# Token levels, attention and experts on one core: a smaller first load, shares moved to GpSimd and ScalarE, and a packed bias product

**Profile.** How to read it: one execution, slowest core, us unless ns; L and a number is a source line. 1 busy time by engine, 2 the same in 40 slices (tenths; PEclk the granted TensorE clock), 3 DMA queues, 4 the chain that set the end, 5 groups by cost and what they waited for, 6 DMA issues and landing times.

```text
span 61.9 us, 980 instructions
## 1 busy us (share of the span) xinstructions
PE 37.3 (60%) x295; PEld 21.6 (35%) x295; DVE 41.3 (67%) x142; ACT 25.2 (41%) x61; POOL 7.4 (12%) x22
## 2 busy tenths in 40 slices
PE   0000015788999979999997979999857860000000
PEld 0000003555734835263792625437554630000000
DVE  2901998979978995899989899577637995000000
ACT  0343782849293306541200737390728693000000
POOL 5160497040000004000300000000000000000000
PEclk9999999999999999999999999999999999985555
DMA  0499639991000014130000079899789899989940
GB/s 0 79 290 293 206 114 384 421 378 71 5 0 0 11 45 154 48 103 0 0 0 0 5 270 385 332 377 381 277 327 360 336 381 381 386 315 382 373 187 17
DMA packets 6893, 12.50 MB, mean 202 GB/s; under 512 B 1180, under 2 KB 1508, under 8 KB 6884
## 3 DMA queue, kind: packets, MB, share of 16 engines
q1 hardware_dynamic: 6608, 12.00, 52.7%
q10 hardware_dynamic: 276, 0.39, 2.0%
HBM read 3.99 MB, written 8.40 MB: 200 GB/s over the span
## 4 chain that ended last, share of the span: by engine, by line
DVE 38%; PE 30%; DMA 8%; issue 6%; DVEq 1%
DMA emb_s<-in_emb 8%; PE ps L1095 7%; DVE stage L818 7%; PE ps L1057 6%; PE ps L1068 3%; PE ps L876 3%; DVE acc L784 2%; DVE onehot L606 2%; PE ps L982 1%; DVE p L677 1%; DVE den L671 1%; DVE scan_out L585 1%; DVE xq L594 1%; PE ps L901 1%; PE ps L1044 1%
## 5 line engine op out<-in xcount | busy, mean ns | idle before, releaser
L501 ACT ACTIVATE stage<-ps 128x512 f32<-128x512 f32 x20 | 10.5, 597 | 6.4 <-PE ps L1095 6.3
L1057 PE MATMUL ps<-ews,xT 128*128 128x512 f32 x24 | 12.8, 625 | 0.0
L818 DVE COPY stage<-ps 128x512 f32<-128x512 f32 x12 | 7.7, 685 | 3.0 <-PE ps L1095 2.9
L881 PE MATMUL ps<-ident,lev 64*128 64x64 bf16 x1 | 0.2, 209 | 8.3 <-DVE lev L589 8.3
L1095 PE MATMUL ps<-res,pick 32*128 32x256 f32 x64 | 4.3, 394 | 1.5 <-issue 0.8
L1068 PE MATMUL ps<-ews,xT 128*128 128x256 f32 x16 | 4.3, 398 | 0.0
L1057 PEld LDWEIGHTS ps<-ews,xT 128*128 128x128 f32 x24 | 3.7, 190 | 1.4 <-issue 0.8
L1095 PEld LDWEIGHTS ps<-res,pick 32*128 32x128 f32 x64 | 3.2, 191 | 2.6 <-issue 1.6
L784 DVE SCALAR_TENSOR_TENSOR acc<-ps,gate_x,acc 128x256 f32<-128x256 f32 x8 | 3.5, 477 | 0.3 <-PE ps L1057 0.3
L1095 PEld LDWEIGHTS ps<-res_part,pick 32*128 32x128 f32 x64 | 2.3, 192 | 3.4 <-ACT stage L501 1.9
L1095 PE MATMUL ps<-res_part,pick 32*128 32x256 f32 x64 | 3.0, 305 | 0.7 <-issue 0.4
(11 more groups left out here) (175 smaller groups left out, 77.8 us busy)
## 6 DMA issues: line engine op xcount, KB each, us to landing
out<-stage SPq DMA_DIRECT2D x32, 256.0 KB, 2.9
ews<-in_ew SPq DMA_DIRECT2D x4, 512.0 KB, 8.0
levB<-lev_dram SPq DMA_DIRECT2D x8, 64.0 KB, 2.0
wk_f<-in_wkT SPq DMA_DIRECT2D x1, 256.0 KB, 4.3
wv_f<-in_wvT SPq DMA_DIRECT2D x1, 256.0 KB, 5.1
wq_f<-in_wqT ACTq DMA_DIRECT2D x1, 256.0 KB, 5.2
wp_f<-in_wpT SPq DMA_DIRECT2D x1, 256.0 KB, 5.4
emb_s<-in_emb ACTq DMA_DIRECT2D x1, 128.0 KB
```

The costliest lines, as they stand in the source:

```text
L501: a.activation(stage[:, b0:b0 + 2, :].rearrange("p b c -> p (b c)"), x_bank(t, r, i), ACT.Copy).then_inc(act_staged, 1)
L818: v.tensor_copy(at, x_bank(t, r, i)).then_inc(dve_staged, 1)
L1057: ins = mm(bank[Y_BANK[s][0]], xT[:, t, k, :], ews[:, n, k, :], start=(k == 0), stop=(k == KC - 1))
```

**Old kernel.**

| what | value |
| --- | --- |
| time, median of 3 (lowest to highest) | 64.39 us (64.1 to 64.52) |
| the profiled execution's own time | 63.75 us |
| its span in the profile | 61.9 us |
| VectorE busy | 41.3 us (67%) |
| TensorE busy | 37.3 us (60%) |
| ScalarE busy | 25.2 us (41%) |
| GpSimd busy | 7.4 us (12%) |
| HBM read, written | 3.99 MB, 8.40 MB |
| gate sum of one tile on VectorE | 0.16 us |
| token load, 32 KB, from issue to landing | 2.0 us |

**Task.**

```python
levels = compute_levels(x)                     # x: (64, 128) tokens, 32 levels
h = level_emb[levels] * 0.15                   # (64, 128, 256)
# quantized attention, 16 heads of 16, on layernorm(h)
xq = quantize(layernorm(h))
q, k, v = xq @ quantize(Wq).T, xq @ quantize(Wkv).T ...
attn = quantize(softmax(quantize(quantize(q) @ quantize(k).T * 0.25)))
h = h + quantize(attn @ quantize(v)) @ quantize(Wproj).T + bproj
# eight experts, the best two by the gate
logits = layernorm(h) @ gate_w.T + gate_b
gate = softmax(where(in_top_2(logits), logits, -inf))
h = h + sum_e gate[e] * (layernorm(h) @ expert_w[e] + expert_b[e])
```

**Patch.** The first load of the embedding brings 32 rows instead of four copies of them; the four copies come later in a load of their own. GpSimd scales them and adds the projection's bias, and ScalarE subtracts the mean of the sum. ScalarE makes the bf16 rows `xq`. GpSimd makes the second tile's product of exponentials and counts. `kept` sums itself into `gsum`. The gates and the experts' biases are each laid out in three parts of 32 partitions (rounded, rounded and remainder against rounded, remainder and rounded), so that the bias product is one float32r product of 96 rows. In the first three rounds of `move` ScalarE makes all four copies, in the fourth two. `expand` goes through the high part of the rows ahead of the low part. Several lines change places.

```diff
         def by_act(n):
-            return n % 4 < 3 if n < QG * ROUNDS else n % 2 == 0
+            return n % 4 < (4, 4, 4, 2)[n // 4] if n < QG * ROUNDS else n % 2 == 0
...
 # sync
             sp.dma_start(w_f["k"][:, :, :], wkT).then_inc(w_in["k"], 16)
+            sp.dma_start(emb4[:, :], emb.rearrange("(a l) c -> a l c", a=1).broadcast_to([4, L, C])).then_inc(emb4_in, 16)
...
-            sp.dma_start(ebs[:, :], eb).then_inc(eb_in, 16)
             for n in range(YT):
                 sp.dma_start(ews[:, n, :, :], ew[:, n]).then_inc(ew_in[n], 16)
+            sp.wait_ge(pad_ready, 1)
+            for part in range(3):
+                sp.dma_start(ebs[32 * part:32 * part + E, :], eb).then_inc(eb_in, 16)
...
 # gpsimd
+            p.memset(ebs[:, :], 0.0).then_inc(pad_ready, 1)
+            p.memset(gate3[:, :, :, :].bitcast(F32), 0.0).then_inc(pad_ready, 1)
...
-            pool.wait_ge(emb_in, 16)
-            p.tensor_scalar(embc[:, :], emb_s[:, :], mv1[:, 0:1], SCALE_EMB, ALU.subtract, ALU.mult).then_inc(embc_ready, 1)
-            pool.wait_ge(embc_ready, 1)
-            pool.wait_ge(bpc_ready, 1)
+            pool.wait_ge(emb4_in, 16)
+            p.tensor_scalar(embs[:, :], emb4[:, :], SCALE_EMB, None, ALU.mult).then_inc(embs_ready, 1)
+            pool.wait_ge(embs_ready, 1)
+            pool.wait_ge(bp_in, 16)
             pool.wait_ge(onehot_ready, 2)
-            p.tensor_tensor(hbc[:, :], embc[:, :], bpc[:, :], ALU.add).then_inc(hbc_ready, 1)
+            p.tensor_tensor(hb[:, :], embs[:, :], bp[:, :], ALU.add).then_inc(hb_ready, 1)
...
+                pool.wait_ge(ex_ready, NT * (blk + 1))
+                pool.wait_ge(cnt2_ready, blk + 1)
+                for half in range(2):
+                    if half == 0:
+                        pool.wait_ge(ext_ready, blk + 1)
+                    else:
+                        pool.wait_ge(pc_ready, 2 * NT * blk + 2)
+                    hs = slice(half * H // 2, (half + 1) * H // 2)
+                    p.tensor_tensor(ext[:, 1, hs], ex[:, 1, hs], cnt2[:, 1:2, :].broadcast_to([128, H // 2, L]), ALU.mult)\
+                        .then_inc(ext1_ready, 1)
...
+                    if isinstance(blk, int) and t == 0:
+                        pool.wait_ge(eb_high, 1)
+                        p.tensor_tensor(eb3[32:64, :], ebs[32:64, :], eb3[32:64, :].bitcast(F32), ALU.subtract)\
+                            .then_inc(eb3_ready, 1)
+                        pool.wait_ge(eb3_ready, 1)
+                    pool.wait_ge(gate_high, NT * blk + t + 1)
+                    p.tensor_tensor(gate3[:, t, 2, 0:E], gate[:, t], gate3[:, t, 0, 0:E].bitcast(F32), ALU.subtract)\
+                        .then_inc(gate3_ready, 1)
...
 # scalar
-            act.dma_start(emb_s[:, :], emb.rearrange("(a l) c -> a l c", a=1).broadcast_to([4, L, C])).then_inc(emb_in, 16)
+            act.dma_start(emb_s[:, :], emb).then_inc(emb_in, 16)
...
             to_bf16("k")
+            act.wait_ge(xq8_ready, 1)
+            a.activation(xq[:, :], xq8[:, :], ACT.Copy, scale=1 / QF).then_inc(xq_ready, 1)
             to_int8("q")
             to_bf16("q")
-            act.wait_ge(bp_in, 16)
-            a.activation(bp_copy[:, :], bp[:, :], ACT.Copy, scale=-1 / C, accum_out=bp_mean[:, :]).then_inc(bp_mean_ready, 1)
...
-            act.wait_ge(bp_mean_ready, 1)
-            a.activation(bpc[:, :], bp[:, :], ACT.Identity, bias=bp_mean[:, :]).then_inc(bpc_ready, 1)
+            to_int8("v")
             act.wait_ge(s_ps, 1)
...
-            to_int8("v")
+            act.wait_ge(hb_ready, 1)
+            a.activation(hb_copy[:, :], hb[:, :], ACT.Copy, scale=-1 / C, accum_out=hb_mean[:, :]).then_inc(hb_mean_ready, 1)
+            act.wait_ge(hb_mean_ready, 1)
+            a.activation(hbc[:, :], hb[:, :], ACT.Identity, bias=hb_mean[:, :]).then_inc(hbc_ready, 1)
...
+                def gate_parts(t):
+                    act.wait_ge(gate_ready, 2 * (NT * blk + t + 1))
+                    a.activation(gate3[:, t, 0:2, 0:E], gate[:, t:t + 1].broadcast_to([128, 2, E]), ACT.Copy)\
+                        .then_inc(gate_high, 1)
...
                 values(1)
+                if first:
+                    act.wait_ge(eb_in, 48)
+                    act.wait_ge(pad_ready, 2)
+                    a.activation(eb3[:, :], ebs[:, :], ACT.Copy).then_inc(eb_high, 1)
+                gate_parts(0)
                 transposed(1)
                 gates(0)
                 residual(1)
                 exponentials(1)
                 if first:
                     move(0, 0)
+                gate_parts(1)
+                if first:
                     move(0, 1)
                 gates(1)
...
 # vector: xq moves to ScalarE; levT and span come ahead of xqT; k_blk goes between past and bsel;
 # hb goes to GpSimd; the second tile's ext goes to GpSimd
...
-                    v.scalar_tensor_tensor(kept[:, t], rank[:, t], K - 0.5, exg[:, t], ALU.is_lt, ALU.mult)\
-                        .then_inc(kept_ready, 1)
+                    v.scalar_tensor_tensor(kept[:, t], rank[:, t], K - 0.5, exg[:, t], ALU.is_lt, ALU.mult,
+                                           accum_out=gsum[:, t:t + 1]).then_inc(kept_ready, 1)
                     dve.wait_ge(kept_ready, n)
-                    v.tensor_reduce(gsum[:, t:t + 1], kept[:, t], axis=AX.X, op=ALU.add).then_inc(gsum_ready, 1)
-                    dve.wait_ge(gsum_ready, n)
...
                 bias(1)
+                result(1)
                 move(0, 3)
-                result(1)
...
 # tensor
                 def gates(t):
-                    pe.wait_ge(gate_ready, 2 * (NT * blk + t) + 1)
-                    nc.tensor.transpose(ps_gT[t], gate[:, t], identF[:, :]).then_inc(gT_ps, 1)
+                    pe.wait_ge(gate3_ready, NT * blk + t + 1)
+                    nc.tensor.transpose(ps_gT[t], gate3[:, t].rearrange("p a e -> p (a e)").bitcast(F32), identF[:, :])\
+                        .then_inc(gT_ps, 1)
...
-                    mm(ps_bias[t], gateT[:, t], ebs[:, :], start=True, stop=True).then_inc(bias_ps, 1)
+                    mm(ps_bias[t], gateT[:, t], eb3[:, :], start=True, stop=True).then_inc(bias_ps, 1)
...
                         if t == 0:
-                            pe.wait_ge(low_ready, blk + 1)
+                            pe.wait_ge(high_ready, blk + 1)
...
-                    for half in range(2):
-                        for n, rows in enumerate(parts):
+                    for n, rows in enumerate(parts):
+                        if n == 1:
+                            pe.wait_ge(low_ready, blk + 1)
+                        for half in range(2):
...
                 project(0)
+                experts(0, 0, k1)
+                logits(0)
                 if first:
                     pe.wait_ge(deep_ready, 1)
                 heads_down(1)
-                experts(0, 0, k1)
-                logits(0)
...
                 last_expert(1, 0)
+                last_expert(1, 1)
                 expand(0, 3)
-                last_expert(1, 1)
```

More of the change, by code:

```diff
@@ L95, in layer_kernel @@
         tok = sb("tok", [B, N], I32)
-        emb_s = sb("emb_s", [128, C])
+        emb_s = sb("emb_s", [L, C])
+        emb4 = sb("emb4", [128, C])
         bp = sb("bp", [128, C])
@@ L102, in layer_kernel @@
         gbB = sb("gbB", [128, E])
-        ebs = sb("ebs", [E, C])
+        ebs = sb("ebs", [96, C])
+        eb3 = sb("eb3", [96, C], F32R)
         ews = sb("ews", [128, YT, KC, 2 * C])
@@ L130, in layer_kernel @@
         pick = sb("pick", [128, GB, N])
-        st1, mv1 = sb("st1", [128, 6]), sb("mv1", [128, 2])
+        st1, mv1 = sb("st1", [L, 6]), sb("mv1", [L, 2])
         ve1, rs1 = sb("ve1", [L, 1]), sb("rs1", [L, 1])
@@ L144, in layer_kernel @@
         v_blk = sb("v_blk", [128, H4, 4, D], BF16)
+        embs = sb("embs", [128, C])
         hb = sb("hb", [128, C])
[L146 to L149, removed]
+        hb_copy = sb("hb_copy", [128, C])
+        hb_mean = sb("hb_mean", [128, 1])
         hbc = sb("hbc", [128, C])
@@ L185, in layer_kernel @@
         gate_x = sb("gate_x", [128, NT, E])
-        gateT = sb("gateT", [E, NT, 128])
+        gate3 = sb("gate3", [128, NT, 3, 32], F32R)
+        gateT = sb("gateT", [96, NT, 128], F32R)
         h1 = sb("h1", [128, NT, C])
@@ L215, in layer_kernel @@
         ps_lg = [bank[3 + 2 * t][:, 0:E] for t in range(NT)]
-        ps_gT = [bank[4 + t][0:E, 128:256] for t in range(NT)]
+        ps_gT = [bank[4 + t][0:96, 128:256] for t in range(NT)]
         ps_bias = [bank[4 + t][:, 256:512] for t in range(NT)]
@@ L222, in layer_kernel @@
         X_BANK = (0, 3, 4, 2), (1, 5, 6, 7)
-        tok_in, emb_in, bp_in = sem("tok_in"), sem("emb_in"), sem("bp_in")
+        tok_in, emb_in, emb4_in, bp_in = sem("tok_in"), sem("emb_in"), sem("emb4_in"), sem("bp_in")
         w_in = {n: sem(f"w{n}_in") for n in "kqvp"}
@@ L236, in layer_kernel @@
         rs1_ready, rs2_ready = sem("rs1_ready"), sem("rs2_ready")
```

(75 more changed lines are left out.)

**Effect.** The edit saved 4.5% of the run time.

The changed kernel takes 61.02 us (median of 10 runs, 60.78 to 61.56) against 64.14 us (10 runs, 63.47 to 64.67) for the kernel before in the same comparison: a ratio on record of 0.955, 95% interval 0.9503 to 0.9597 (the two medians divide to 0.951, inside it). The profiled execution took 61.16 us with a span of 59.2 us.

The account below looks back on a forecast made before the run. The prediction took the output stores to set the end, after a serial chain from the embedding: 1.4 + 0.67 + 0.2 + 0.15 + 0.3 = 2.7 us earlier first store, net 2.6, giving 61.8; it predicted 61.7 us, range 60.4 to 63.1.

Parts of the forecast that it names:

- The first store sets the end: Output stores: the time falls by what the first store gains (2.7 us), less what the stores then wait for copies.
- Of the load's 2.6 us, 1.4 are left at the exponentials: Kernel start: embedding load lands near 3.3 us, not 5.88; behind key-weight casts and table passes 1.4 us is left.
- The table's passes ahead of the exponentials: Before the exponentials: biased table made by GpSimd (0.73 us a pass), centred by two ScalarE passes (about 1.1 us).
- The second tile's count product on GpSimd: On VectorE's chain: moving this product to GpSimd, which has time for it, brings the first store 0.67 us sooner.
- the gate sum: Ahead of the first store: the gate sum gives 0.2 us.
- the logits: Ahead of the first store: logits before the second tile's transposes give 0.1 to 0.2 us, counted as 0.15.
- the high part first: First expansion: it no longer waits for the low part, 0.43 us, of which 0.3 stays.
- A dip of the stores from the late expansion: Store phase: last first-tile expansion after one more expert product may add about 0.5 us, most of it given back.
- The slower end: GpSimd's passes slow VectorE, ScalarE alone starves the stores, early gain lost: about 65.2 us; chance of slower 0.03.

**Why the prediction was right, and where its terms were not.**

The main cause is the small first load of the embedding, with the four copies kept behind the key weights. With it alone, and the table's path that it forces, the kernel before went from 64.36 to 61.88 us (ratio 0.9617); with the old load put back and everything else changed, it took 64.25 us (ratio 0.9968). The full change, 61.02 us against 64.14 (ratio 0.955), adds 0.4 us by the ratios and 0.6 by the medians to the load's 2.5, and the intervals of the two (0.9503 to 0.9597 and 0.9557 to 0.9678) overlap a little: that the other shares gave anything is likely, not shown.

- *The first store sets the end.* Right. From the first store to the end of the span it was 26.74 us before and 26.53 after; the queue moves 8.4 MB in both. The first store came 2.49 us sooner where 2.7 was forecast.
- *Of the load's 2.6 us, 1.4 are left at the exponentials.* This was the mis-sized term: 2.36 us were left (13.70 to 11.34). The step that failed took the key weights to land at 5.72 us as before, so that the normalized rows would wait behind their casts and reach TensorE near 7.5 instead of 9.4. But the 128 KB broadcast no longer ran in front of those weights: their first cast started at 4.96, and TensorE transposed the rows at 6.63, 2.79 us sooner than before (9.42). With the copies put into the other queue, right behind the small load, the statistics still started at 3.34, but the cast at 6.32, and the time was 62.7 us (ratio 0.9755). The wait that the prediction named is real; the change moves its end too.
- *The table's passes ahead of the exponentials cost part of it.* Right. With the load alone, the way from the statistics to the first store was 30.01 us, and 29.26 before: 0.75 us. In the full change 2.79 us at the transposes became 2.36 at the exponentials.
- *The second tile's count product on GpSimd gives 0.67, the gate sum 0.2, the logits 0.15, the high part first 0.3.* Together 1.3 us were forecast; behind the exponentials the full change's lead grew by only 2.49 - 2.36 = 0.13 us. The first gains did come in part: the count product raised the lead to 3.10 us at tile 1's probabilities (21.70 to 18.60), but at the statistics of tile 0 VectorE then waited for TensorE, and 2.78 were left; with the gate sum the lead was 3.01 at the first pick. Then two were lost. GpSimd's subtraction for the packed bias ran from 23.91 for 0.72 us, beside VectorE's first pick, which took 1.00 us instead of 0.48; with the float32 bias product of before put back the pick took 0.48 and the first store came 0.52 us sooner. And the high part first gave nothing in this order: the first copy waited on ScalarE's own exponential for the next gates (31.95), which stands ahead of it (32.07). In the kernel before the same pair stood at 34.44 and 34.56, while the expansion, from 33.77 for 0.76 us, was done at 34.53: the two tied, so freeing the expansion alone could give nothing, and the prediction took it for the only bound. With the copy put ahead of the exponential it started at 31.78, so the 0.3 us are there when both are moved.
- *A dip of the stores from the late expansion, mostly given back.* About right, by its parts too: from first store to end it took 26.53 us, 0.21 less than before. With the store phase of before put back it was 25.84, so the new phase cost 0.69 us, where some 0.5 were forecast; with the float32 bias product put back alone it was 27.25, so the packed bias gave 0.72 back. Each is the difference of two traces.
- *The slower end: GpSimd slows VectorE, ScalarE alone starves the stores, and the early gain is lost, 65.2 us.* The first mechanism is real, and the price, for which no sum was given, was too high: 0.52 us at the pick, of which the time shows nothing, since the stores with the float32 bias product then waited in their fourth round instead (65 GB/s in one slice, ratio 0.9538). ScalarE's larger share was not tried by itself; whatever it costs is within the 0.69 us of the new store phase. The early gain was not lost.

So the total (2.6 us forecast, which makes 61.8 of 64.39, though 61.7 was written) was close partly by luck: a first term under-sized by 1.0 us met later ones over-sized by 1.2.

**What to carry to other kernels.**

When a load at the start is made smaller, ask which loads ran beside it or behind it: they land sooner too, and a wait that seemed to cap the gain may move with them. Where a copy or a product is to start sooner, look at what stands ahead of it on its own engine, even an instruction of 0.2 us; the wait that is named last may not be the one that holds. And a gain ahead of a queue that is nearly full counts only if each later round can follow: a first store 0.52 us sooner was worth nothing when the fourth round came no earlier.

**What the runs showed of the hardware.**

The broadcast of 128 KB landed at 5.90 us in the trace of before and at 6.78 us in that of the changed kernel with the old load, while the 32 KB load let the statistics start between 3.34 and 3.44 us in six traces, in the changed kernel without a wait for it (the load is given as 1.7 us from its issue at 0.79); how far the broadcast's landing spreads from one execution to the next was not followed up. The early loads hold each other up: with the broadcast issued beside the key weights and not behind them, those weights, issued at 1.42 us in both, were given as 4.9 us to landing and not 3.5, and were first used at 6.32 us and not 4.96.

A GpSimd pass beside a VectorE instruction made the pick take 1.00 us instead of 0.48, and a product of 128x256 (`v_blk`) 0.79 instead of 0.42, each beside a GpSimd pass of 0.67 to 0.72 us; a float32 sum (`den`) beside such a pass took 0.69 us as before. The Trainium skill, page "SBUF — State Buffer", section "SBUF: two separate sides", says that the two engines share a pair of ports as an exclusive lock, so that one of them blocks for the other's whole instruction, and that only some VectorE instructions take it. The trace agrees: the pick ended 0.28 us after the pass (24.91 to 24.63) and the product 0.28 us after its pass (15.95 to 15.67), and with the four copies loaded right behind the small load, where the pick started 0.28 us behind the pass, it ended 0.27 us after it; the sum was not delayed. The delay of 0.52 us is still less than the pass's 0.72; what the pick did beside the pass no row shows.
